# A graph kernel of two layers: one normalisation and one square move to ScalarE, two comparisons change form, and every engine's order is rewritten

## The chip, the cores and the metric

The kernel runs on one core of a Trainium2 chip. The time is device microseconds of that core for one launch, lower is better. The engines of the core work side by side, each through its own list of instructions in order, and meet only at semaphores: TensorE (PE for matmuls, PEld for its weight loads), VectorE (DVE), ScalarE (ACT), GpSimd (POOL) and SyncE (SP), which here only issues loads.

## What is computed

32 graphs of 256 nodes with 64 features. A three-layer graph convolution with an output projection is added to the input and normalised; then a PNA layer (mean, maximum, minimum and standard deviation over the neighbours, each also scaled by two functions of the log degree) is added and normalised again.

```python
h = relu(adj @ (h @ W + b))                      # three times, W0, W1, W2
x = layernorm(x + (h @ Wout + bout) * nodemask)
h_mod = concat(x_i, x_j) @ W_pre + b_pre         # = u_i + v_j
mean = sum_j adj * h_mod / max(deg, 1)
var  = relu(sum_j adj * h_mod**2 / max(deg, 1) - mean * mean)
mx, mn = max and min of h_mod over the neighbours (adj > 0)
m = concat(mean, mx, mn, sqrt(var + eps))
x = layernorm(x + concat(x, m, m * amp, m * att) @ W_post + b_post)
```

## The kernel before

**Stages.** A graph passes through some five turns of one long, unrolled pipeline. Its first turn has the transposed adjacency matrix, the first graph layer and the bookkeeping that sorts the nodes by their number of neighbours (`count`, `rank`, `sum_places`, `turn_perm`, `number`). The second has the other graph layers (`agg1`, `msg_2`, `agg2`, `out_mm`) and the first normalisation's statistics; the third `turn_x1` and `uv`, which give u and v; then `sum_neighbours`, with the degree and the two moments in one product; and the maxima in fourteen slots: slot k picks for each node its k-th neighbour with a 0/1 matrix (`onehot`), TensorE multiplies it with v in two half-precision parts (`vhi`, `vlo`), and VectorE reduces PSUM to the best so far. Since few nodes have many neighbours, slot k covers only the first CAPS[k] sorted nodes. The work of the slots is packed into seven units, `slots(b, 0)` to `slots(b, 6)`, taken by `take_best`, in two PSUM banks. The last turn transposes everything (`turn_best`, `turn_ms`) and does the projection (`finish`), `combine` and the second normalisation.

**Turns.** `every_turn` calls for t from -1 to 37 the function `opening` (t < 4), `turn` or `closing` (t from 30) of each engine. Each of these functions is a list written by hand: which step of which graph comes next on that engine. Graph t starts while graph t - 4 ends, so that one turn holds the work of about one graph. Steps of several graphs meet in the buffers, and each step waits on semaphores for its inputs and for free space. Nothing else sets an order: what stands in the list waits for what stands before it.

**What the change touches.** The onehot matrices of slots 4 and up are made by `match_onehots` (L1512): one TENSOR_TENSOR compares the codes with a table of slot numbers, a group of slots at a time (GROUPS). Slots 0 to 3 are made by `make_onehots` (L1498): a TENSOR_SCALAR compares with a constant. The first normalisation is `norm1` on VectorE (L1481), (y - mean) * rs. The second one is done on ScalarE already, as a copy with scale rs and bias -mean * rs (`norm2`, L1123), with the bias from `shift2` (L1488). The squared mean of v is `square_q1` on POOL (L1927), followed by vb = q2 - q1^2 (L1930). ScalarE loads a table of functions where it passes from Sqrt to Ln and back (L1081, L1045), once in two turns for each.

On TensorE the names are `turn_adj` L486, `agg0` L499, `h1` L507, `msg_1` L515, `agg1` L524, `msg_2` L531, `agg2` L539, `out_mm` L548 and L549, `count` L560, `rank` L571, `sum_places` L580, `turn_perm` L591, `number` L606, `turn_x1` L619, `uv` L632, `sum_neighbours` L645, the slots L667 (vhi) and L668 (vlo), `turn_best` L683, `turn_ms` L700 to L705, `finish` L715 and L716. Each f32 product is two instructions in the trace for each one of the program, each with its own weight load. The operand named first after "out<-in" in these rows may be either; shapes are given as stationary and moving.

Of the kernel before, what the change touches and what calls it, by code (L numbers as in the profile page):

```python
# [6 lines left out]
def gcn_pna_program(nc, x, adj, nodemask, W0, b0, W1, b1, W2, b2, Wout, bout,  # L7
# [4 lines left out]
    ALU = mybir.AluOpType  # L12
# [10 lines left out]
    GROUPS = ((4, 5), (5, 6), (6, 8), (8, 14))  # L23
# [24 lines left out]
    with ctx:  # L48
# [63 lines left out]
        rs1 = sb("rs1", [P, NH])  # L112
        x1 = sb("x1", [P, 2, NH, P])
# [118 lines left out]
        x1_ready = sem("x1_ready")  # L232
        x1_turned = sem("x1_turned")
# [199 lines left out]
        def _(pe):  # L433
# [285 lines left out]
            def opening(t):  # L719
                if live(t - 2):  # L720
                    out_mm(t - 2, 1)
                if live(t - 1):
                    turn_perm(t - 1)
                if live(t):
                    turn_adj(t)
                    if first(t):
                        keep_busy(6, pS[0])
                if first(t - 2):
                    turn_shift()
                if live(t - 3):  # L730
                    sum_neighbours(t - 3)
                if live(t - 1):
                    number(t - 1)
                    agg1(t - 1)
                if live(t - 3):
                    slots(t - 3, 0)
                    slots(t - 3, 1)
                if live(t):
                    agg0(t)
                if live(t - 3):  # L740
                    slots(t - 3, 2)
                if live(t - 1):
                    msg_2(t - 1)
                if live(t):
                    count(t)
                    rank(t)
                    if first(t):
                        keep_busy(2, pS[0])
                if live(t - 2):
                    turn_x1(t - 2)  # L750
                if first(t):
                    turn_mask()
                if live(t - 3):
                    slots(t - 3, 3)
                    slots(t - 3, 4)
                if live(t):
                    h1(t)
# [6 lines left out]
                if live(t - 2):  # L764
                    uv(t - 2)
                if first(t - 1):
                    sum_squares()
                if live(t):
                    msg_1(t)
                if live(t - 1):  # L770
                    out_mm(t - 1, 0)

            def turn(t):
                if live(t - 2):
                    out_mm(t - 2, 1)
                if live(t - 1):
                    turn_perm(t - 1)
                if live(t - 4):
                    slots(t - 4, 5)
# [1268 lines left out]
```

## Time and profile before

| | us |
|---|---|
| median of 3 runs | 440.37 (439.84 to 440.48) |
| the profiled execution | 439.93 |
| its span, first to last instruction | 438.1 |
| PE busy, PEld busy | 423.8, 385.0 |
| DVE busy | 403.2 |
| ACT busy | 355.9 |
| POOL busy | 234.4 |

The profiled execution stands 0.44 us under the median; 1.8 us of its time lie outside the span. A matmul's record begins where the matmul begins and ends by a model, and the next one begins long before that end. So for TensorE the distance from one start to the next is what counts, and a merged row of n instructions spans n - 1 such distances and one full duration.

### The profile page before, as it was taken

The page shows a single profiled execution, that of the slowest core. Times are in us where ns is not written, and L with a number is a line of the kernel's source. Part 1 is how long each engine was busy: PE and PEld are TensorE (multiplying, and loading weights), DVE is VectorE, ACT ScalarE, POOL GpSimd, SP SyncE. Part 2 cuts the span into 40 slices and gives each one's busy share as a digit, 9 for nine tenths or more (in the row PEclk, how much of TensorE's full clock was granted, in tenths as well). Part 3 has the DMA queues.
Part 4 walks back from the last instruction along what each step waited for, and adds up shares of the span by engine and source line. Part 5 has one row for each costly group of instructions (what it writes and reads, how often), then busy time and mean ns, then how long its engine had stood idle before and what let it go on. Part 6 is the DMA issues. An engine that isn't in the chain of part 4 may idle for free. (4 is left out here: it accounts for less than half of the span.)

```text
span 438.1 us, 14473 instructions
## 1 busy us (share of the span) xinstructions
PE 423.8 (97%) x4028; PEld 385.0 (88%) x4028; DVE 403.2 (92%) x1679; ACT 355.9 (81%) x1140; POOL 234.4 (53%) x549
## 2 busy tenths in 40 slices
PE   8999999999999999999999999999999999999881
PEld 6899999999999999999999999999999999998661
DVE  4799999999999999999999999999999999999950
ACT  3668789798888979888897988889798888979672
POOL 4056556555555565655456554655655465656631
PEclk9999999999999999999999999999999999999997
DMA  4211111011111101111110111111011110000000
GB/s 125 79 32 33 32 33 36 17 31 38 37 37 33 37 15 32 38 38 38 31 39 14 32 37 38 40 31 32 20 31 39 39 38 8 7 9 8 9 7 23
DMA packets 28249, 14.20 MB, mean 32 GB/s; under 512 B 19333, under 2 KB 28166, under 8 KB 28166
## 3 DMA queue, kind: packets, MB, share of 16 engines
q1 hardware_dynamic: 18630, 10.80, 8.9%
q10 hardware_dynamic: 9536, 2.42, 2.3%
q8 instruction: 37, 0.61, 0.6%
q14 instruction: 46, 0.38, 0.3%
HBM read 11.12 MB, written 2.10 MB: 30 GB/s over the span
## 5 line engine op out<-in xcount | busy, mean ns | idle before, releaser
L1524 DVE TENSOR_REDUCE best<-pS 128x32 f32<-128x256 f32 (+10 forms) x352 | 152.2, 469 | 4.3 <-PE pS L668 4.2
L667 PE MATMUL pS<-onehot,vhi 128*128 128x252 f16 (+8 forms) x704 | 112.8, 233 | 0.8 <-DVE best L1524 0.7
L668 PE MATMUL pS<-onehot,vlo 128*128 128x252 f16 (+8 forms) x704 | 112.6, 232 | 0.0
L667 PEld LDWEIGHTS pS<-onehot,vhi 128*128 128x128 f16 x704 | 66.5, 97 | 4.4 <-DVE best L1524 1.8
L668 PEld LDWEIGHTS pS<-onehot,vlo 128*128 128x128 f16 x704 | 66.2, 97 | 3.7
L1512 DVE TENSOR_TENSOR onehot<-code,numbers 128x480 f16<-128x480 f16 (+2 forms) x128 | 56.5, 457 | 0.0
L1913 POOL TENSOR_TENSOR ratio<-deg,rdeg 128x2 f32<-128x2 f32 x32 | 6.7, 208 | 58.7 <-DVE rdeg L1543 58.7
L1886 POOL TENSOR_TENSOR vfull<-vv,shift 128x128 f32<-128x128 f32 x32 | 14.6, 456 | 41.7 <-ACT vv L1024 25.0
L645 PE MATMUL pU<-vv,adjT 128*128 128x129 f32 x256 | 35.8, 282 | 0.0
L524 PE MATMUL pG<-adjT,msg 128*128 128x256 f32 x128 | 34.7, 393 | 0.0
L715 PE MATMUL pC<-Wst,msmx 128*128 128x192 f32 x128 | 33.6, 345 | 0.9 <-ACT msmx L1090 0.9
L1498 DVE TENSOR_SCALAR onehot<-code 128x512 f16<-128x512 f16 x128 | 34.4, 308 | 0.0
L1956 POOL TENSOR_TENSOR za<-scaled 128x128 f32<-128x128 f32 x32 | 14.6, 455 | 35.9 <-ACT scaled L1102 35.9
L539 PE MATMUL pG<-adjT,msg 128*128 128x256 f32 x128 | 33.1, 381 | 0.0
L499 PE MATMUL pG<-adjT,xa 128*65 128x256 f32 x128 | 32.8, 378 | 0.3 <-ACT adjT L956 0.3
L716 PE MATMUL pC<-Wmx,msmx 128*128 128x192 f32 x128 | 31.2, 326 | 0.0
L645 PEld LDWEIGHTS pU<-vv,adjT 128*128 128x128 f32 x256 | 31.0, 191 | 0.0
L1938 POOL TENSOR_TENSOR ms<-ru,q 128x128 f32<-128x128 f32 x32 | 14.9, 464 | 26.9 <-ACT ru L1063 26.9
L1950 POOL TENSOR_TENSOR var<-su,vb 128x128 f32<-128x128 f32 x32 | 21.6, 674 | 9.2 <-ACT su L1071 5.7
L632 PE MATMUL pU<-Wuv,x1T 65*128 65x192 f32 x128 | 26.4, 328 | 0.0
L1016 ACT ACTIVATE x1T<-pU 65x256 f32<-65x256 f32 x32 | 12.2, 380 | 16.8 <-PE pU L619 15.6
L1123 ACT ACTIVATE zo<-z,nb,rs 128x64 f32<-128x64 f32 x64 | 25.2, 458 | 0.4 <-DVE nb L1488 0.4
(176 smaller groups left out, 1373.3 us busy)
## 6 DMA issues: line engine op xcount, KB each, us to landing
adjn<-in_adj_dram SPq DMA_DIRECT2D x32, 256.0 KB, 2.7
xa<-in_x_dram SPq DMA_DIRECT2D x32, 64.0 KB, 2.0
out_dram<-zo ACTq DMA_DIRECT2D x32, 64.0 KB, 1.7
bias<-in_L_gnn_b_dram ACTq DMA_DIRECT2D x2, 64.0 KB, 3.3
Wst<-in_L_gnn_W_post_dram SPq DMA_DIRECT2D x2, 48.0 KB
Wmx<-in_L_gnn_W_post_dram SPq DMA_DIRECT2D x2, 48.0 KB
W1s<-in_L_gnn_W_dram ACTq DMA_DIRECT2D x1, 64.0 KB, 2.8
W2s<-in_L_gnn_W_dram ACTq DMA_DIRECT2D x1, 64.0 KB, 3.3
```

The costliest lines, as they stand in the source:

```text
L499: ins = mm(pG1[0:D + 1, 0:N], xa[:, xat, mh, :], adjT[:, at, mh, :], start=(mh == 0), stop=(mh == 1))
L524: ins = mm(pG2[:, 0:N], msg1[:, mh, :], adjT[:, at, mh, :], start=(mh == 0), stop=(mh == 1))
L539: ins = mm(pG2[:, 0:N], msg2[:, mh, :], adjT[:, at, mh, :], start=(mh == 0), stop=(mh == 1))
L632: ins = mm(pU_uv[:, nh, :], x1T[:, xt, nh * P:(nh + 1) * P], Wuv[:, :, :].rearrange("k a b -> k (a b)"), start=True, stop=True)
L645: ins = mm(pU_s[:, nh, :], adjT[:, at, mh, nh * P:(nh + 1) * P], vv[:, mh, :], start=(mh == 0), stop=(mh == 1))
L667: mm(dst, vhi[:, par, h, :], oh, start=True, stop=False)
L668: ins = mm(dst, vlo[:, par, h, :], oh, start=False, stop=True)
L715: mm(pC_y[:, nh, :], msmx[:, 0, n], Wst[:, :, :].rearrange("k a b -> k (a b)"), start=True, stop=False)
L716: ins = mm(pC_y[:, nh, :], msmx[:, 1, n], Wmx[:, :, :].rearrange("k a b -> k (a b)"), start=False, stop=True)
L1498: v.tensor_scalar(onehot[:, par, k, :, :, 0:c], code[:, cat, :, :].rearrange("p h (k c) -> p h k c", k=NH)[:, :, :, 0:c], float(RANK0 + k ...
L1512: v.tensor_tensor(dst, codes.to_broadcast([P, z - a, NH * NH, c]), numbers[group][:, :, :, :], ALU.is_equal)\
L1524: v.tensor_reduce(best1[:, par, :, c0:c1], pS[bank_of(b, u)][:, at:at + w].rearrange("p (k n c) -> p n c k", n=NH, c=c1 - c0), AX, ALU.max ...
```

## The change

ScalarE gets two steps. `norm1` leaves VectorE, where `shift1` makes the bias -mean * rs instead, and becomes two ScalarE copies with scale and bias. The square of `square_q1` leaves POOL; POOL keeps the subtraction as `spread_q1`. The onehots of slots 4 and 5 are made by `make_onehots`, with a constant each, not by a table; GROUPS loses two entries. All the lists are rewritten, with the same steps of the same graphs:

- TensorE: the turn's boundary moves, so that a turn begins with `agg1`. From there on the cyclic order differs too: `slots` 0 stands a turn's end earlier, ahead of `agg1`; `turn_x1` follows `agg0`; `rank` and `h1` come after `out_mm`, both halves of which now follow `finish`; `sum_places` precedes `uv`; `sum_neighbours` follows `rank`; `msg_1` follows `turn_perm`.
- ScalarE: `copy_code`, `copy_best` and `sd_2` move past the turn's end; `norm1` closes the turn; `high_part`, `relu1` and `copy_ranks` come late.
- VectorE and POOL: new lists to match. POOL's `opening` is empty and its indices are larger by one or two, but a list has no clock: its steps keep nearly the same sequence, with `signed_u` after `combine`, `low` and `ratios`.

```diff
-    GROUPS = ((4, 5), (5, 6), (6, 8), (8, 14))
+    GROUPS = ((6, 8), (8, 14))
...
+            def norm1(b, par=None):
+                par = spot(b, 2, par)
+                act.wait_ge(nb1_ready, b + 1)
+                act.wait_ge(y_ready, 2 * b + 2)
+                act.wait_ge(x1_turned, past(b - 1))
+                for h in range(NH):
+                    af(x1[:, par, h, 0:D], y[:, h, :], ACT.Identity, bias=nb1[:, h:h + 1], scale=rs1[:, h:h + 1])\
+                        .then_inc(x1_ready, 1)
...
+            def square_q1(b):
+                act.wait_ge(q_ready, 2 * b + 2)
+                act.wait_ge(vb_ready, past(b))
+                af(q1sq[:, :, :], q[:, :, 0:D], ACT.Square).then_inc(q1sq_ready, 1)
...
-                for h in range(NH):
-                    v.tensor_scalar(x1[:, par, h, 0:D], y[:, h, :], mv1[:, h, 0:1], rs1[:, h:h + 1], ALU.subtract,
-                                    ALU.mult).then_inc(x1_ready, 1)
+                dve.wait_ge(x1_ready, past(2 * b))
+                v.scalar_tensor_tensor(out=nb1[:, :], in0=mv1[:, :, 0], scalar=-1.0, in1=rs1[:, :], op0=ALU.mult,
+                                       op1=ALU.mult).then_inc(nb1_ready, 1)
...
-            def square_q1(b):
+            def spread_q1(b):
                 pool.wait_ge(q_ready, 2 * b + 2)
-                g.tensor_tensor(q1sq[:, :, :], q[:, :, 0:D], q[:, :, 0:D], ALU.mult).then_inc(q1sq_ready, 1)
...
+                    make_onehots(t - 1, [4, 5])
```

TensorE in a full turn, from `agg2` on, before: `uv` (L632) stands behind `agg2` (L539), `h1` (L507) behind `uv`, and `finish` (L715) behind the last matmul of a unit of slots.

```order
L539 MATMUL pG<-adjT,msg 128x256 x2
L632 MATMUL pU<-Wuv,x1T 128x192 x2
L507 MATMUL pG<-aggT,W0b 128x256
L580 MATMUL pR<-sel,upto 128x32
L581 MATMUL pR<-sel,ones 128x32
...
L668 MATMUL pS<-onehot,vlo 128x80
L715 MATMUL pC<-Wst,msmx 128x192
L716 MATMUL pC<-Wmx,msmx 128x192
...
L548 MATMUL pG<-Wouts,hT 128x64
L549 MATMUL pG<-boutp,oneb 128x64
L667 MATMUL pS<-onehot,vhi 128x240
```

The same place after the change.

```order
L541 MATMUL pG<-adjT,msg 128x256 x2
L582 MATMUL pR<-sel,upto 128x32
L583 MATMUL pR<-sel,ones 128x32
L634 MATMUL pU<-Wuv,x1T 128x192 x2
L717 MATMUL pC<-Wst,msmx 128x192
L718 MATMUL pC<-Wmx,msmx 128x192
...
L550 MATMUL pG<-Wouts,hT 128x64
L551 MATMUL pG<-boutp,oneb 128x64
L550 MATMUL pG<-Wouts,hT 128x64
L551 MATMUL pG<-boutp,oneb 128x64
L509 MATMUL pG<-aggT,W0b 128x256
L573 MATMUL pT<-tri,maskT 128x128 x4
```

`uv` now stands behind the two short matmuls of `sum_places`, `finish` behind `uv`, and the second `out_mm` and `h1` each behind the single short bf16 matmul of an `out_mm`.

ScalarE around the end of a turn, before: from the `std` of one graph to the start of the next turn (`relu2`, L972).

```order
L1078 ACTIVATE var<-var 128x128
L1081 ACT_TABLE_LOAD
L1081 ACTIVATE ms<-var,epsvar 128x2x64
L991 ACTIVATE permT<-pR 128x256
L1009 ACTIVATE sd<-mv,epscol 128x2
L956 ACTIVATE adjT<-pT 128x512
L1001 ACTIVATE code<-pC 128x512
L1109 ACTIVATE sd<-mv,epscol 128x2
L1115 ACTIVATE besthi<-pR 128x256
L972 ACTIVATE hT<-pG 128x256
L1055 ACTIVATE q<-pU,rdeg 128x128 x2
```

The same place after the change, of a turn without a table load there.

```order
L992 ACTIVATE coden<-pT 128x512
L1155 DMA out_dram<-zo 128x2x64
L1017 ACTIVATE sd<-mv,epscol 128x2
L1102 ACTIVATE var<-var 128x128
L1105 ACTIVATE ms<-var,epsvar 128x2x64
L999 ACTIVATE permT<-pR 128x256
L964 ACTIVATE adjT<-pT 128x512
L1026 ACTIVATE x<-y,nb,rs 128x64 x2
L1073 ACTIVATE q<-pU,rdeg 128x128 x2
L1133 ACTIVATE sd<-mv,epscol 128x2
L1139 ACTIVATE besthi<-pR 128x256
L980 ACTIVATE hT<-pG 128x256
```

The two copies of `norm1` (L1026) are new ahead of `scale_q` (L1073), and the copy of the codes has left the place between the adjacency copy and `copy_best`.

## Rows read from the trace of the kernel before

**Rows 1.** Page, busy time: engine, us, share of the span, instructions.

```profile
PE 423.8 (97%) x4028; PEld 385.0 (88%) x4028; DVE 403.2 (92%) x1679; ACT 355.9 (81%) x1140; POOL 234.4 (53%) x549
```

**Rows 2.** Timeline of PE, first and 28th `turn_best`: start, us of the merged row.

```profile
36.09 0.38 PE L683 MATMUL pR<-ident,best 128*128 128x128 f32 x2
...
382.76 0.38 PE L683 MATMUL pR<-ident,best 128*128 128x128 f32 x2
```

**Rows 3.** Waits from 58 to 380 us, longest first: total us, times, longest.

```profile
POOL ratio L1913 <- DVE rdeg L1543: 49.7, 25, 2.0
...
DVE hits L1424 <- PE pR L581: 3.4, 12, 0.3
```

**Rows 4.** Busy us (instructions) by engine in two single turns.

```profile
203.01:215.85 12.84, 12.84 (x125) 11.83 (x124) 12.52 (x54) 9.78 (x35) 6.97 (x16) 1.00 0.12 32
344.25:357.10 12.85, 12.85 (x126) 11.84 (x125) 12.59 (x51) 12.22 (x38) 7.20 (x17) 1.00 0.12 33
```

**Rows 5.** Timeline of PE in a full turn: start, us of the merged row.

```profile
202.09 1.08 PE L524 MATMUL pG<-adjT,msg 128*128 128x256 f32 x4
...
207.19 1.03 PE L539 MATMUL pG<-adjT,msg 128*128 128x256 f32 x4
208.05 0.82 PE L632 MATMUL pU<-Wuv,x1T 65*128 65x192 f32 x4
208.70 0.59 PE L507 MATMUL pG<-aggT,W0b 65*128 65x256 f32 x2
...
209.71 0.56 PE L715 MATMUL pC<-Wst,msmx 128*128 128x192 f32 x2
...
210.43 0.49 PE L715 MATMUL pC<-Wst,msmx 128*128 128x192 f32 x2
...
211.69 0.62 PE L515 MATMUL pG<-W1s,hT 128*128 128x128 f32 x4
```

**Rows 6.** Timeline of PE in the fill, where other steps stand side by side.

```profile
12.94 0.65 PE L507 MATMUL pG<-aggT,W0b 65*128 65x256 f32 x2
...
21.18 0.90 PE L632 MATMUL pU<-Wuv,x1T 65*128 65x192 f32 x4
...
22.36 0.33 PE L548 MATMUL pG<-Wouts,hT 128*128 128x64 f32 x2
...
22.56 0.41 PE L548 MATMUL pG<-Wouts,hT 128*128 128x64 f32 x2
```

**Rows 7.** Weight loads, the whole run: busy us, mean ns of one.

```profile
L667 PEld LDWEIGHTS pS<-onehot,vhi 128*128 128x128 f16 x704 | 66.5, 97 | 4.4 <-DVE best L1524 1.8 <-issue 0.2
...
L507 PEld LDWEIGHTS pG<-aggT,W0b 65*128 65x128 f32 x64 | 11.0, 190 | 0.1
```

**Rows 8.** DVE groups from 87.45 to 344.25 us (20 turns): busy us, mean ns.

```profile
L1498 DVE TENSOR_SCALAR onehot<-code 128x512 f16<-128x512 f16 x80 | 20.6, 297 | 0.0
...
L1481 DVE TENSOR_SCALAR x<-y,mv,rs 128x64 f32<-128x64 f32 x40 | 14.7, 410 | 0.0
...
L1512 DVE TENSOR_TENSOR onehot<-code,numbers 128x352 f16<-128x352 f16 x20 | 11.9, 595 | 0.0
L1512 DVE TENSOR_TENSOR onehot<-code,numbers 128x448 f16<-128x448 f16 x20 | 9.6, 478 | 0.0
...
L1488 DVE SCALAR_TENSOR_TENSOR nb<-mv,rs 128x2 f32<-128x2 f32 x20 | 5.7, 286 | 0.0
```

**Rows 9.** ACT groups, the whole run: busy us, mean ns.

```profile
L1123 ACT ACTIVATE zo<-z,nb,rs 128x64 f32<-128x64 f32 x64 | 25.2, 458 | 0.4 <-DVE nb L1488 0.4
...
L1078 ACT ACTIVATE var<-var 128x128 f32<-128x128 f32 x32 | 10.7, 334 | 0.0
```

**Rows 10.** Busy us by engine, as rows 4, in three turns of the drain.

```profile
395.30:405.40 10.10, 9.66 (x91) 8.32 (x89) 9.60 (x35) 9.54 (x31) 7.17 (x17) 1.00 0.04 9
405.40:414.70 9.30, 8.01 (x76) 6.58 (x76) 9.17 (x35) 6.68 (x27) 6.64 (x17) 1.00 0.05 10
414.70:424.00 9.30, 7.92 (x80) 6.42 (x79) 6.54 (x28) 7.81 (x22) 4.81 (x13) 1.00 0.04 10
```

More of the change, by code:

```diff
@@ L876, in closing @@
                     uv(t - 2)
-                if live(t - 3):
-                    if t - 3 == B - 1:
-                        keep_busy(2, pG1)
-                    slots(t - 3, 3)
+                if live(t):
+                    sum_places(t)
+                if live(t - 1):
+                    agg2(t - 1)
                 if live(t - 4):
@@ L888, in closing @@
                     slots(t - 3, 4)
+                if live(t + 1):
+                    turn_adj(t + 1)
+                if live(t - 2):
+                    sum_neighbours(t - 2)
+                if live(t - 3):
+                    if t - 3 == B - 1:
+                        keep_busy(2, pG1)
+                    slots(t - 3, 5)
                 if live(t):
+                    turn_perm(t)
                     msg_1(t)
-                if live(t - 1):
-                    out_mm(t - 1, 0)
+                if live(t - 3):
+                    if t - 3 == B - 1:
+                        keep_busy(2, pG1)
+                    slots(t - 3, 6)
+                if live(t):
+                    number(t)
+                if live(t - 2):
+                    slots(t - 2, 0)
             def sum_over():
@@ L1133, in opening, with turn @@
             def opening(t):
+                if live(t - 3):
+                    scale_q(t - 3)
                 if live(t - 1):
                     relu2(t - 1)
+                if live(t):
+                    copy_agg0(t)
+                if live(t - 3):
+                    square_q1(t - 3)
+                    scale_u(t - 3)
+                if live(t - 2):
+                    copy_x1T(t - 2)
+                if first(t - 1):
+                    get_shift()
+                if live(t):
+                    relu1(t)
+                if live(t - 2):
+                    v_parts(t - 2)
+                if live(t - 1):
+                    relu3(t - 1)
+                if live(t - 3) and (t - 3) % 2 == 1:
+                    log_deg(t - 3, 2, slice(0, 2))
+                if live(t - 3):
+                    scale_uc(t - 3)
+                if live(t):
+                    copy_ranks(t)
+                if live(t - 2):
+                    high_part(t - 2)
+                if live(t - 3):
+                    std(t - 3)
+                if live(t - 1):
+                    copy_code(t - 1)
+                if live(t):
+                    copy_permT(t)
+                if live(t - 1):
+                    sd_1(t - 1)
+                if live(t + 1):
+                    copy_adjT(t + 1)
+                if live(t - 1):
+                    norm1(t - 1)
+            def turn(t):
                 if live(t - 3):
                     scale_q(t - 3)
+                if live(t - 5):
+                    sd_2(t - 5)
+                if live(t - 4):
+                    copy_best(t - 4)
+                if live(t - 1):
+                    relu2(t - 1)
+                    copy_code(t - 1)
+                if live(t - 3):
+                    square_q1(t - 3)
                     scale_u(t - 3)
```

724 lines of the change are left out of this document (331 added, 393 removed).

## The prediction, before the result was known

> **What bounds the kernel now.** I read the busy shares first. PE has 97%, DVE 92%, ACT 81% [rows 1], so two engines could be the bound and the shares don't settle it. Next I looked at the distance of one turn from the next: 27 turns lie between `turn_best` at 36.09 and at 382.76 [rows 2], which is 346.67 / 27 = 12.84 us a turn. Then the waits between 58 and 380 us [rows 3]: TensorE is nowhere the one that waits. VectorE waits for TensorE (3.4 us in 12 times for `sum_places`), ScalarE and POOL wait for others, PE for nobody. In a single turn PE's records fill 12.84 us, DVE is busy for 12.5 [rows 4]. So in the full turns TensorE works through its own list and 12.84 us is the length of that list. Work taken off VectorE there frees nothing; only a shorter list of TensorE would, or a wait that arises.
>
> The list's length isn't only its products. The same product takes a different time by what stands ahead of it. An f32 product of 4 x 256 columns takes 1.08 us in `agg1`, behind matmuls of 128 columns in half precision, and 1.03 in `agg2`, behind 252 columns [rows 5]. `finish` begins with 0.56 behind a slot's 80 columns, and its next pair takes 0.49 behind f32 [rows 5]. `uv` takes 0.82 behind f32 [rows 5] and 0.90 behind the 32-column matmuls of `sum_places` in the fill [rows 6]. `h1` takes 0.59 behind f32 [rows 5] and 0.65 behind `rank` [rows 6]. `out_mm` takes 0.33 behind an f32 product and 0.41 behind the single bf16 matmul of the other half [rows 6]. I read it so: a load of 128 f32 columns is recorded with 190 ns, a half-precision one with 97 [rows 7]; it runs beside the matmul ahead of it, and what sticks out behind a short matmul is paid by TensorE. The prices are then 0.08 us behind 32 columns or one bf16 matmul of 64, 0.07 behind 80 or 88, 0.05 behind 128, 0.02 behind 240, nothing behind f32.
>
> **The change, part by part.**
>
> TensorE's list in a full turn has the same products, with other neighbours:
> - `uv` goes from behind `agg2` to behind `sum_places`: +0.08.
> - The second `out_mm` goes from behind `msg_1` to behind the bf16 matmul of the first: +0.08.
> - `h1` goes from behind `uv` to behind a bf16 matmul: the nearest row is that second `out_mm`, +0.08 (at least 0.06, the row behind `rank`).
> - `msg_1` goes from behind 240 columns of slots to behind `turn_perm`, 128 columns in half precision: +0.03 to +0.05; I take 0.05.
> - `msg_2` goes from behind `rank` to behind 80 columns of slots: +0.02.
> - `finish` goes from behind a slot to behind `uv`: -0.07.
> - `sum_neighbours` goes from behind 88 columns to behind `rank`: -0.02. `agg1` stays behind short half-precision matmuls: 0. The few others come to 0.01 and less.
>
> That is +0.22 us a turn, 13.06 after 12.84. Over the 27 turns of rows 2 it is +5.9; the next turn has the same steps in `closing`, +0.2. Sum +6.1, from +4.9 (0.18 a turn) to +7.
>
> VectorE loses `norm1`, two of 410 ns, and gets `shift1`, as L1488, 286 ns [rows 8]. The comparison of 352 elements took 595 and that of 448 took 478; in the form with a constant 512 elements take 297 [rows 8], so both together save at least 0.48. Together 0.82 - 0.29 + 0.48 = 1.0 us a turn off VectorE. In the full turns this is worth 0: TensorE is the cover of all of it, and VectorE will wait more for TensorE's results. The spread of `norm1` (two instructions of 64 elements) against its small size suggests that it waits for something shared: 410 ns is more than the 297 for eight times the elements. The Trainium skill (SBUF — State Buffer, "SBUF: two separate sides") has VectorE and GpSimd arbitrate for one pair of ports by an exclusive lock, so that `norm1` and `square_q1` leaving would shorten what stays, too; by that rule another few tenths a turn go from VectorE, and the sum for the full turns stays the same.
>
> ScalarE gets `norm1`, priced as the second normalisation's copies, two of 458 ns, and the square, nearest row L1078 with the same 128x128 elements, 334 ns [rows 9]: +1.25 us of busy time, less in distance since the records overlap. Its turns have 9.8 us and, with both table loads, 12.2 [rows 4]: mean 11.0, after it 12.2 of 13.06. It fits in the mean. In the turns with table loads it is 13.4 of overlapped busy time, more than a turn, and half a microsecond has to be caught up in the next one. Does TensorE feel it? The three results of that stretch are the copy of the adjacency matrix, x1 and q. Behind `norm1` at the end of the turn come `scale_q`, `sd_2`, `copy_best`, `relu2`. On TensorE `msg_2` wants `relu2` only behind `turn_best`, two units of slots, `agg0`, `turn_x1` and a third unit, about 2.7 us after `agg1` has ended (0.86 for `agg0`, the distance from 207.19 to 208.05 of an `agg2` of the same columns [rows 5], and by estimate from columns 1.4 for the units and 0.4 for the two transposes); `turn_x1` wants x1 2.9 us into the turn. ScalarE's stretch from `norm1` to `relu2` is about 0.7 + 0.5 + 0.2 + 0.3 + 0.3 = 2 us. So I take 0, with bounds 0 and +0.5 a pair of turns, +7 in all.
>
> The new waits: `norm1` waits for `nb1_ready`, which VectorE gives behind `add_bias1`, late in the turn. Queued behind it on ScalarE are the four steps just named. POOL's subtraction now waits for ScalarE's square; queued behind it are `mean_of` and with it uc, which `scale_uc` wants some 3 us later. POOL has 7 of 12.84 us [rows 4]. 0 for both.
>
> The drain. Three turns there take 10.1, 9.3 and 9.3 us, and in the first two VectorE has 9.60 and 9.17 busy while TensorE has fallen to 8.0 in the second [rows 10]: there VectorE is the bound and its 1.0 us counts. What is late next is TensorE, busy for 9.66 of the first one's 10.1 and for 8.01 of the second one's 9.3. I take -0.6 for the first and -1.0 for the second. The third is a chain over several engines; unit 0 of the last graph's slots is now done a turn ahead of units 1 to 6, worth about one unit's reduction, -0.5. Together -2.1, from -3 to 0. The last 14 us behind 424.0 are one graph's chain with the same steps: 0.
>
> The fill, up to 36.09 us [rows 2]. Unit 0 of the first graph's slots moves ahead of `number` and `agg1`, which is 0.4 us of TensorE's work placed where it waited before; `scale_weights` moves to the end of VectorE's first turn, where it may wait for its loads, `split_bout` a turn later. I take -0.5, from -1 to +1.
>
> Sum: 439.93 + 6.1 - 2.1 - 0.5 = 443.4 against the profiled execution. This stood 0.44 under the median of 440.37; with half of that I say 443.6 us.
>
> **The rivals.**
> 1. The neighbours cost nothing in the new order, since what I read as loads that stick out is a wait that just moves. For it: the load's share isn't shown as idle time anywhere. Against it: the same product differs by its predecessor in the fill as well, where the rest of the order is another [rows 6]. Then only fill and drain remain: 439.9 - 2.6 = 437.3, and with a third of the price still paid 439.3. Chance 0.13.
> 2. VectorE is the bound, and TensorE's 97% is only overlap. The Trainium skill (Perfetto Trace Analysis, "Identifying the Most-Contended Engine") judges TensorE by its weight loads' share and not by its matmuls'. By that rule, PEld with 88% stands behind DVE with 92% [rows 1]. As a mechanism here: each turn would shorten by VectorE's 1.0 us until TensorE's bare products stop it, some 0.4 us lower: -0.4 x 27 - 2.6 = -13, 426.5. Against it: TensorE never waits for VectorE in 25 turns [rows 3]. Chance 0.03.
> 3. The other side again, and worse: ScalarE in the turns with table loads takes the place of the bound. If half a microsecond per pair of turns reaches TensorE, through `relu2` or the adjacency copy, it is 13 x 0.5 = +6.5, 450; with a part of it 446 to 450. It decides once ScalarE's stretch from `norm1` to `relu2` exceeds some 3.5 us into the turn. Chance 0.15.
> 4. The drain and the fill give their most (-4) and the neighbours their least (+4.9): 440.8, within 0.2% (0.9 us, about what a measurement of this kernel can tell from no change) of before. Chance 0.10.
> 5. The forecast: slower, 441.5 to 445.5, likeliest 443.6. Chance 0.59.
>
> **How the numbers follow.** Slower by over 0.2%: 0.59 + 0.15 = 0.74. Within 0.2%: 0.10 and a part of rival 1, together 0.12. Faster: 0.14. The range leaves out rival 2, most of rival 1 and the far end of rival 3: 439.5 to 448.5.
>
> **What would show it.** Right: 27 distances of `turn_best` of 13.06 us, no wait of PE between 58 and 380 us, `uv` merged at 0.90 and the second `out_mm` at 0.41 in every full turn, `finish`'s first pair at 0.49, DVE near 11.5 of 13.06 with idle time that `yout`, `counts` and the slots end, drain turns under 9.5. Rival 1: 12.84 again. Rival 3: distances that alternate by pairs, and PE waiting for ACT hT or adjT. Wrong altogether: a turn under 12.8, which would mean that TensorE's list has time in it that I haven't seen.

## The result, and the profile after: 3.7% slower

| | before | after |
|---|---|---|
| median, us | 440.17 (439.84 to 440.48) | 456.35 (455.81 to 456.75) |
| ratio | | 1.0367, 95% interval 1.0349 to 1.0385 |
| profiled span | 438.1 | 454.2 |

The prediction said 443.6, range 439.5 to 448.5. The direction was right, the size was not: +16.2 us where +3.2 was forecast. The page after, busy time, which answers to [rows 1]:

```profile
PE 432.4 (95%) x4028; PEld 388.1 (85%) x4028; DVE 383.0 (84%) x1647; ACT 380.6 (84%) x1236; POOL 204.7 (45%) x515
```

VectorE lost 20 us of busy time and the kernel got longer. I first cut the span at `turn_best` (now L685), as in [rows 2]. The timeline of PE has the first one, three in a row from the middle, and the 26th to 28th and the last:

```profile
37.63 0.38 PE L685 MATMUL pR<-ident,best 128*128 128x128 f32 x2
...
222.49 0.38 PE L685 MATMUL pR<-ident,best 128*128 128x128 f32 x2
235.68 0.33 PE L685 MATMUL pR<-ident,best 128*128 128x128 f32 x1
248.79 0.38 PE L685 MATMUL pR<-ident,best 128*128 128x128 f32 x2
...
367.54 0.33 PE L685 MATMUL pR<-ident,best 128*128 128x128 f32 x1
381.14 0.38 PE L685 MATMUL pR<-ident,best 128*128 128x128 f32 x2
395.22 0.38 PE L685 MATMUL pR<-ident,best 128*128 128x128 f32 x2
...
438.29 0.33 PE L685 MATMUL pR<-ident,best 128*128 128x128 f32 x1 [0.16 <-DVE best L1558]
```

| stretch | before | after | difference | forecast |
|---|---|---|---|---|
| fill, to the first `turn_best` | 36.1 | 37.6 | +1.5 | -0.5 |
| 25 full turns | 321.0 | 329.9 | +8.9 | +5.5 |
| two turns on | 25.7 | 27.7 | +2.0 | +0.4 |
| the last four turns (drain) | 41.2 | 43.1 | +1.9 | -1.9 |
| tail behind the last `turn_best` | 14.1 | 15.9 | +1.8 | 0 |

The full turns are no longer alike. They alternate, mostly 13.27 and 13.12, where before all were 12.84. In the kernel before TensorE waited for nobody between 58 and 380 us. The waits between 58 and 390 us say that it now waits for VectorE in every second turn, and VectorE for ScalarE:

```profile
DVE rs L1503 <- ACT sd L1017: 6.1, 12, 0.5
...
PEld pR L685 <- DVE best L1558: 5.3, 12, 0.6
```

One such place, followed over the three engines. ScalarE's timeline (start, length), up to `sd_1`:

```profile
205.90 1.28 ACT L1017 ACT_TABLE_LOAD   x1
207.20 0.30 ACT L1017 ACTIVATE sd<-mv,epscol 128x2 f32<-128x2 f32 x1
```

VectorE's, where `inverse_sd1` waits for it, and `add_bias1` and the last unit of reductions (L1558) stand behind:

```profile
207.53 0.17 DVE L1503 RECIPROCAL rs<-sd 128x2 f32<-128x2 f32 x1 [0.51 <-ACT sd L1017]
207.61 0.42 DVE L1409 TENSOR_TENSOR msg<-pG,bias 128x256 f32<-128x256 f32 x1
...
208.64 1.30 DVE L1558 TENSOR_REDUCE best<-pS 128x16 f32<-128x288 f32 x4
```

and TensorE's, where `agg1` is followed by a late `turn_best`:

```profile
208.23 1.08 PE L526 MATMUL pG<-adjT,msg 128*128 128x256 f32 x4
209.37 0.44 PE L685 MATMUL pR<-ident,best 128*128 128x128 f32 x2
```

ScalarE has gone through the logarithm and back to Sqrt. The first step that needs the Sqrt table is now `sd_1` (before, it was `std`, which stands ahead of it), so the reload of 1.28 us lies directly in the chain statistics, `sd_1`, `inverse_sd1`, last reductions, `turn_best`. The reductions don't use the result of `inverse_sd1`; they wait because they stand behind it in VectorE's list. Of the four reductions merged from 208.64 the first two are the last unit, the others belong to the next graph, and `turn_best` starts at 209.37. In the turns without a table load TensorE has no such wait.

The neighbours, for comparison with [rows 5] and [rows 6], in a full turn of PE's timeline after:

```profile
372.99 0.90 PE L634 MATMUL pU<-Wuv,x1T 65*128 65x192 f32 x4
373.73 0.49 PE L717 MATMUL pC<-Wst,msmx 128*128 128x192 f32 x2
...
375.23 0.41 PE L550 MATMUL pG<-Wouts,hT 128*128 128x64 f32 x2
...
375.51 0.67 PE L509 MATMUL pG<-aggT,W0b 65*128 65x256 f32 x2
...
377.74 0.66 PE L517 MATMUL pG<-W1s,hT 128*128 128x128 f32 x4
```

`uv` 0.90 after 0.82, the second `out_mm` 0.41, `h1` 0.67 after 0.59, `msg_1` 0.66 after 0.62, `finish` 0.49 after 0.56: each within 0.01 of its price. Two things make the turn longer, then, and the experiments have to size them apart.

### The profile page after: what moved, and what is told of

The parts are those of the page before. It is cut to its first block, busy times and chain, and to the rows that moved or that the text cites. A ratio compares the mean times of both kernels' runs of the same rounds, so it can differ in the third digit from the quotient of the medians.

```text
span 454.2 us, 14535 instructions
## 1 busy us (share of the span) xinstructions
PE 432.4 (95%) x4028; PEld 388.1 (85%) x4028; DVE 383.0 (84%) x1647; ACT 380.6 (84%) x1236; POOL 204.7 (45%) x515
## 4 chain that ended last, share of the span: by engine, by line
PE 80%; issue 7%; ACT 5%; DVE 4%; ACTq 1%; DMA 1%; SPq 1%; POOL 1%; DVEq 0%; POOLq 0%
PE pS L669 9%; PE pS L670 9%; PE pG L541 6%; PE pG L501 6%; PE pU L634 5%; PE pC L717 5%; PE pG L526 5%; PE pC L718 5%; PE pU L647 5%; PE pG L533 4%; PE pG L509 3%; PE pG L517 2%; ACT scaled L1126 2%; PE pT L488 2%; PE pC L702 2%
## 5 line engine op out<-in xcount | busy, mean ns | idle before, releaser
L1558 DVE TENSOR_REDUCE best<-pS 128x32 f32<-128x256 f32 (+10 forms) x352 | 152.7, 473 | 9.4 <-PE pS L670 9.1
L1532 DVE TENSOR_SCALAR onehot<-code 128x512 f16<-128x512 f16 (+1 forms) x192 | 58.6, 346 | 0.0
L1958 POOL TENSOR_TENSOR vb<-q,q1sq 128x128 f32<-128x128 f32 x32 | 15.3, 478 | 86.1 <-issue 84.9
L717 PE MATMUL pC<-Wst,msmx 128*128 128x192 f32 x128 | 31.6, 328 | 1.8 <-ACT msmx L1114 1.6
L1113 ACT ACTIVATE msmx<-pC 128x256 f32<-128x256 f32 x32 | 12.2, 383 | 21.1 <-PE pC L707 21.0
L634 PE MATMUL pU<-Wuv,x1T 65*128 65x192 f32 x128 | 28.4, 344 | 0.0
L1473 DVE TENSOR_SCALAR perm<-places,pos 128x128 f16<-128x128 f16 x64 | 24.1, 417 | 1.3 <-DVE pos L1464 0.3
L1026 ACT ACTIVATE x<-y,nb,rs 128x64 f32<-128x64 f32 x64 | 24.4, 432 | 0.6 <-DVE nb L1515 0.6
L717 PEld LDWEIGHTS pC<-Wst,msmx 128*128 128x128 f32 x128 | 22.4, 190 | 2.9 <-ACT msmx L1114 2.8
```

Of the source, the lines that this page charges most:

```text
L634: ins = mm(pU_uv[:, nh, :], x1T[:, xt, nh * P:(nh + 1) * P], Wuv[:, :, :].rearrange("k a b -> k (a b)"), start=True, stop=True)
L717: mm(pC_y[:, nh, :], msmx[:, 0, n], Wst[:, :, :].rearrange("k a b -> k (a b)"), start=True, stop=False)
L1532: v.tensor_scalar(onehot[:, par, k, :, :, 0:c], code[:, cat, :, :].rearrange("p h (k c) -> p h k c", k=NH)[:, :, :, 0:c], float(RANK0 + k ...
L1558: v.tensor_reduce(best1[:, par, :, c0:c1], pS[bank_of(b, u)][:, at:at + w].rearrange("p (k n c) -> p n c k", n=NH, c=c1 - c0), AX, ALU.max ...
```

## The experiments

The theories. A: the new order lengthens TensorE's list by exposed weight loads (13.06 us a turn) and puts `sd_1`'s table load into a chain that ends at `turn_best`. B: the operations moved to ScalarE cost by themselves, whatever the order. In the names of the variants, `noln` stands for no logarithm.

**Operations and orders apart.** `ops_only` has the lists of before and the operations of after; ScalarE's `norm1` stands behind `scale_q`, `square_q1`, `log_deg` and `copy_agg0`:

```diff
+                if live(t - 2):
+                    norm1(t - 2)
...
-                    match_onehots(t - 2, 0)
+                    make_onehots(t - 2, [4])
```

> The lists of before on all four engines, with the changed operations in them: norm1 as two copies on ScalarE (ahead of copy_x1T, a turn later than in the changed kernel), the square on ScalarE behind scale_q, slots 4 and 5 with constants. Theory A (what costs is the order of TensorE's list, and the place of sd_1 behind the reload of the Sqrt table): the turns of TensorE stay at 12.84 us, the time is 438 to 441 us; a few tenths may go in the drain since VectorE has 1 us less a turn. Theory B (what costs is the work given to ScalarE, 1.25 us a turn): turns of 13.0 to 13.2, distances that alternate with the table loads, 446 to 452 us.

Measured: 459.32 us, ratio 1.0442 (1.0418 to 1.0465). Both theories missed. The turns alternate between 12.84 and 13.81:

```profile
223.54 0.38 PE L685 MATMUL pR<-ident,best 128*128 128x128 f32 x2
237.36 0.38 PE L685 MATMUL pR<-ident,best 128*128 128x128 f32 x2
250.20 0.38 PE L685 MATMUL pR<-ident,best 128*128 128x128 f32 x2
```

with this wait, in every second turn:

```profile
PEld pU L621 <- ACT x L1020: 12.6, 13, 1.4
```

TensorE's `turn_x1` waits for the normalised x, which I had put behind the logarithm and its table load. The turns without a load are 12.84 to the hundredth: the extra work on ScalarE costs nothing there. `ops_early` moves `norm1` ahead of the load:

```diff
                     scale_q(t - 3)
                     square_q1(t - 3)
+                if live(t - 2):
+                    norm1(t - 2)
                 if live(t - 3) and (t - 3) % 2 == 1:
                     log_deg(t - 3, 2, slice(0, 2))
                 if live(t):
                     copy_agg0(t)
-                if live(t - 2):
-                    norm1(t - 2)
```

> As ops_only, with one difference: ScalarE's norm1 stands ahead of the logarithm and its table load, not behind them. In ops_only TensorE waited in every second turn for the normalised x (13.81 us against 12.84). If the price of the moved operations is only that they stand behind a table load on an engine that others wait for, all turns are 12.84 now and the time is 437 to 441 us. If the 1.25 us more on ScalarE is itself too much for its turns with table loads, they stay longer than 12.84 by some tenths: 442 to 448 us.

Measured: 448.97 us, 1.0202 (1.0188 to 1.0216). Ten us less for one step's place, but still 12.84 and 13.31. Now the next step behind the load is late, the copy of x1T, and `uv` waits for it:

```profile
PEld pU L634 <- ACT x1T L1028: 7.3, 12, 0.6
```

`early_noln` takes the table loads away:

```diff
-                af(lg[:, which, :], deg[:, which, :], ACT.Ln, bias=1.0).then_inc(lg_ready, graphs)
+                af(lg[:, which, :], deg[:, which, :], ACT.Identity, bias=1.0).then_inc(lg_ready, graphs)
```

> As ops_early (the lists of before, the moved operations, norm1 ahead of the logarithm), with the logarithm replaced by a copy plus one, so that ScalarE never changes its table; the degree scalers are then other numbers. ops_early had 12.84 and 13.31 us in turn; in the long turns TensorE's uv waited for ScalarE's copy of x1T. If ScalarE's extra work costs only where it meets a table load, all turns are 12.84 now: 12 x 0.47 and about 1 us in the drain less than 449.0, so 442 to 443.5 us. If the work costs by itself, turns over 12.84 stay.

Measured: 441.10 us, 1.0022 (1.0012 to 1.0031), all full turns 12.84. So theory B holds only in this form, in the lists of before: 1.25 us more on ScalarE is free in a full turn without a table load, and costs 0.5 to 1.0 us in a turn with one.

`orders_only` is the reverse, the lists of after with the operations of before:

```diff
-                    shift1(t - 1)
+                    norm1(t - 1)
...
-                    make_onehots(t - 1, [4, 5])
+                    match_onehots(t - 1, 0)
+                    match_onehots(t - 1, 1)
```

> The lists of the changed kernel with the operations of before: norm1 on VectorE where shift1 stands, the square on POOL, slots 4 and 5 by the table. Theory A (orders): TensorE's turns are at least as long as in the changed kernel, 13.12 to 13.3, and the time is 455 us or more; VectorE has 1 us a turn more, so the wait of turn_best for the last reductions grows, up to 460 to 465 us. Theory B (the operations): the time falls back to 440 to 446 us.

Measured: 465.41 us, 1.0566 (1.0548 to 1.0584), as theory A said (455 or more; the upper end of 465 that it named is passed by 0.4). In the new order TensorE waits for VectorE's last reductions in nearly every turn:

```profile
PEld pR L683 <- DVE best L1530: 12.9, 24, 0.8
```

| | operations of before | operations of after |
|---|---|---|
| lists of before | 440.2 | 449.0 (459.3 with `norm1` behind the load) |
| lists of after | 465.4 | 456.35 |

The two parts depend on each other: in the new lists the three changed operations together save 9 us, since there VectorE is in the chain; in the old lists they cost 9. Which of the three saves how much in the new lists was not measured.

**The table load in the new order.** `after_noln` makes the same edit of the logarithm in the changed kernel, `before_noln` in the kernel before.

> The changed kernel with the logarithm of the degree replaced by a copy plus one, so that ScalarE never changes its table; the degree scalers are then other numbers, nothing else is left out. If the turns of 13.27 us come from sd_1 standing behind the reload of the Sqrt table, all full turns are 13.12, the waits of TensorE for the last reductions and of VectorE for sd_1 between 58 and 390 us are gone, the turn of 14.08 us at 381 loses its wait of 0.9 us, and the tail behind the last turn_best loses about 0.5: 13 x 0.15 + 0.9 + 1 + 0.5 = 4 to 5 us less than the changed kernel, 451.5 to 452.5. If the 13.27 has another cause, the time stays at 456.

> The kernel before with the logarithm of the degree replaced by a copy plus one, so that ScalarE never changes its table; the degree scalers are then other numbers, nothing else is left out. If the table loads were hidden behind TensorE's list in the kernel before and only the new order lays them open, the turns stay at 12.84 us and only the drain may gain, up to 2 us: 438 to 440.2 us. If table loads cost in any order, the time falls by 4 to 5 us as in the changed kernel: 435 to 436 us.

Measured: `after_noln` 450.87 us, 1.0232 (1.0215 to 1.0249), which is 5.5 us less than the changed kernel (three of its four executions have the lower clock in the drain that is told under `after_swap`; the fourth took 449.8). All full turns are equal:

```profile
220.27 0.38 PE L685 MATMUL pR<-ident,best 128*128 128x128 f32 x2
233.33 0.38 PE L685 MATMUL pR<-ident,best 128*128 128x128 f32 x2
246.39 0.38 PE L685 MATMUL pR<-ident,best 128*128 128x128 f32 x2
```

That is 13.06, and not the 13.12 that I expected: the wait cost 0.27 us for each pair of turns (26.39 after 26.12), in both of its turns. And 13.06 is the prediction's length of TensorE's list. `before_noln`: 439.47 us, 0.9986 (0.9976 to 0.9995), its turns 12.84. In the old order the table loads were hidden in the full turns; the last turn of the drain is 8.5 us where it was 9.2. One behaviour of the chip beside it: the Trainium skill (ScalarE: Activation LUTs, "What ACT_TABLE_LOAD costs") gives 1283 ns for the load, which the 1.28 here matches, and a further drain of about 1380 ns for every switch. In this trace the load starts at 205.90, 0.02 us behind the end of the copy ahead of it, and `sd_1` starts at 207.20, 1.30 us behind the load's start. So nothing of such a drain shows on either side; the measurement decides.

`after_swap` keeps the logarithm and puts other work into the wait:

```diff
+                if live(t):
+                    add_bias1(t)
                 if live(t - 1):
                     inverse_sd1(t - 1)
-                if live(t):
-                    add_bias1(t)
```

> The changed kernel with two steps of VectorE's full turn swapped: add_bias1 goes ahead of inverse_sd1, which is the step that waits for ScalarE's sd_1 behind the reload of the Sqrt table. If that wait is what makes TensorE's turns longer than 13.06 (over the last reductions, which stand behind it on VectorE, to turn_best), 0.3 to 0.4 us of useful work now lies in the wait, and most of the 0.27 us for each pair of turns goes: pairs of 26.12 to 26.2 after 26.39, 2.5 to 3.4 us in all, 453 to 454 us. If the reload acts in another way (ScalarE late everywhere), pairs stay at 26.4 and the time at 456.

Measured: 454.01 us, 1.0299 (1.0282 to 1.0316), 2.3 us less than the changed kernel. Of its 25 full turns 21 are 13.06, and together they take 3.0 us less than in the changed kernel:

```profile
142.61 0.38 PE L685 MATMUL pR<-ident,best 128*128 128x128 f32 x2
155.67 0.38 PE L685 MATMUL pR<-ident,best 128*128 128x128 f32 x2
168.73 0.38 PE L685 MATMUL pR<-ident,best 128*128 128x128 f32 x2
```

So the wait goes over VectorE's list, by the step that stands first behind it. A part of the gain is lost again, because the last turn of the drain took 10.3 us where it took 8.7 in the changed kernel. The windows of that turn, here,

```profile
427.00:437.10 10.10, 8.27 (x66) 6.54 (x63) 5.35 (x20) 7.25 (x20) 3.72 (x9) 0.83 0.03 8
```

and in the changed kernel,

```profile
429.60:438.30 8.70, 6.86 (x68) 5.52 (x66) 5.62 (x20) 6.58 (x20) 3.73 (x9) 1.00 0.04 9
```

differ in the granted clock, 0.83 against 1.00: for a part of the turn TensorE ran at 1.2 instead of 2.4 GHz. Two of the five executions of `after_swap` have a higher mean clock, 0.992 and 0.995 after 0.988 and 0.989, and take 452.7 us, not 454.0 to 454.5. `after_noln` has the same 0.83 in its last drain turn, behind one in which TensorE was busy for 8.0 of 10.3 us; the changed kernel had 8.0 of 10.3 there too and kept its clock. So the clock alone can make a drain turn 1.6 us longer, and small differences of these turns prove little.

**The neighbours.** `after_mended` changes three neighbours in the changed kernel's full turn (`out_both` issues both f32 products of `out_mm`, then both bf16 ones):

```diff
+                if live(t):
+                    sum_places(t)
                 if live(t - 1):
                     agg2(t - 1)
-                if live(t):
-                    sum_places(t)
                 if live(t - 2):
                     uv(t - 2)
+                if live(t):
+                    h1(t)
...
-                    out_mm(t - 1, 1)
-                    out_mm(t - 1, 0)
-                if live(t):
-                    h1(t)
+                    out_both(t - 1)
```

> The changed kernel with three neighbours of TensorE's full turn mended and nothing else: sum_places goes ahead of agg2, so that uv stands behind agg2 and h1 behind uv; the two halves of out_mm run as f32, f32, bf16, bf16, so that no f32 load stands behind a short bf16 matmul. Neighbour theory: uv, h1 and the second out_mm lose 0.08 us each, 0.24 a turn, turns of 12.88 and 13.03 after 13.12 and 13.27, 25 to 26 turns, 6 us: 450 to 451 us. Rival (the lengthening is a wait that moves): 456 us, with the same 13.2 a turn.

Measured: 460.41 us, 1.0462 (1.0444 to 1.0479), 4 us more than the changed kernel, with turns of 13.03 and 13.74. Neither theory. The likely reason, which no run here separates: `h1` ahead of `finish`, and both f32 halves of `out_mm` ahead of the bf16 ones, make `out_mm` later, and `out_mm` is where that same chain begins. In one turn its first bf16 matmul starts 8.3 us behind `turn_best`, and 7.65 in the changed kernel. `add_x` (L1438) waits for `out_mm` in every turn, 19.9 us in all where it was 5.8 in the changed kernel, and `turn_best` waits for the reductions:

```profile
DVE y L1438 <- PE pG L561: 19.9, 25, 0.9
...
PEld pR L695 <- DVE best L1568: 9.1, 24, 0.7
```

`noln_mended` takes the table loads away and leaves `h1` in its place:

```diff
+                if live(t):
+                    sum_places(t)
                 if live(t - 1):
                     agg2(t - 1)
-                if live(t):
-                    sum_places(t)
...
-                    out_mm(t - 1, 1)
-                    out_mm(t - 1, 0)
+                    out_both(t - 1)
```

> The changed kernel without table loads (its logarithm is a copy plus one, so the degree scalers are other numbers), with two neighbours of TensorE's full turn mended and every step else in its place: sum_places ahead of agg2, so that uv stands behind agg2, and out_mm as f32, f32, bf16, bf16. Without table loads the full turn was 13.06 us. Neighbour theory: uv and the second out_mm lose 0.08 each: 12.90 in every turn, about 446.7 us. Rival (a chain over other engines, from out_mm over the statistics to turn_best, has no slack left and sets the turn): over 12.95, with VectorE's last reductions waited for by TensorE in every turn.

Measured: 448.90 us, 1.0194 (1.0178 to 1.0209), turns of 13.03. TensorE waits for nobody there, so the rival is out, but so is my 12.90. The timeline of PE shows where the two prices were lost:

```profile
224.40 1.11 PE L541 MATMUL pG<-adjT,msg 128*128 128x256 f32 x4
225.34 0.81 PE L644 MATMUL pU<-Wuv,x1T 65*128 65x192 f32 x4
...
227.30 0.55 PE L559 MATMUL pG<-Wouts,hT 128*128 128x64 f32 x4
227.69 0.22 PE L561 MATMUL pG<-boutp,oneb 96*128 96x64 bf16 x2
```

`uv` fell from 0.90 to 0.81, and `agg2`, which now stands behind the 32 columns, rose from 1.04 to 1.11. The two halves of `out_mm` take 0.45 from their start to the start of `h1`, and took 0.48 in `after_noln`. I read it as above: a second f32 load behind an f32 matmul of only 64 columns sticks out as well, which contradicts the prediction's price of nothing behind f32. The edit had moved the exposed loads, not removed them.

`before_plus` is the clean test, in the kernel before:

```diff
+                if live(t):
+                    turn_adj(t)
                 if live(t - 3):
                     sum_neighbours(t - 3)
-                if live(t):
-                    turn_adj(t)
                 if live(t - 1):
-                    number(t - 1)
                     agg1(t - 1)
+                    number(t - 1)
...
                     agg0(t)
-                    rank(t)
                 if live(t - 1):
                     msg_2(t - 1)
                 if live(t):
                     count(t)
+                    rank(t)
```

> The kernel before with other neighbours in TensorE's full turn and nothing else: turn_adj and sum_neighbours change places, agg1 goes ahead of number, msg_2 ahead of rank, count ahead of rank. By the prices of the prediction sum_neighbours loses 0.07 (and turn_adj gets 0.02), agg1 0.05, msg_2 0.05, turn_ms 0.02: 0.17 to 0.19 a turn, turns of 12.65 to 12.67 us, some 26 turns, 435.3 to 436 us. Rival (no such price, or another engine's chain is as long as TensorE's list and takes over at once): 12.84 a turn, 440 us.

Measured: 437.04 us, 0.9930 (0.9917 to 0.9944). Eight of 25 full turns are 12.65 to 12.67, as priced, the others mostly 12.76 to 12.82, with a new wait of TensorE for VectorE's `select_keys`:

```profile
PEld pR L580 <- DVE sel L1418: 4.1, 12, 0.4
```

Once TensorE's list was 0.18 shorter, VectorE (12.5 us busy of 12.84 in [rows 4]) was there at once, as `plus_slots` confirms. It adds the one part of the change that only takes work away:

```diff
-    GROUPS = ((4, 5), (5, 6), (6, 8), (8, 14))
+    GROUPS = ((6, 8), (8, 14))
...
-                    match_onehots(t - 2, 0)
+                    make_onehots(t - 2, [4])
```

> The kernel before_plus (the kernel before with better neighbours on TensorE, 437.0 us, turns of 12.66 but for every second one, which is 12.76 and later 12.82) with one part of the change: the onehots of slots 4 and 5 made with constants, in their old places, which takes 0.48 us a turn off VectorE. If VectorE has become as long as TensorE's list in before_plus (it is TensorE that waits there for select_keys), all turns are 12.66 now and the drain, where VectorE is the bound, gains a little: 434.5 to 436 us. If the longer turns have another cause, 437.

Measured: 435.82 us, 0.9898 (0.9883 to 0.9913), 20 of 25 full turns 12.66:

```profile
239.58 0.28 PE L683 MATMUL pR<-ident,best 128*128 128x128 f32 x1
252.24 0.28 PE L683 MATMUL pR<-ident,best 128*128 128x128 f32 x1
264.90 0.28 PE L683 MATMUL pR<-ident,best 128*128 128x128 f32 x1
```

This is the version that beats both kernels, by 4.5 and 20.5 us; `before_plus` is 3 us ahead of the kernel before. `slots_only` makes the second of its two edits alone.

> The kernel before with one part of the change alone: the onehots of slots 4 and 5 are made with constants, in their old places; 0.48 us a turn less on VectorE. With TensorE's list as the bound of the full turns these stay at 12.84 us, and only the first turns of the drain, where VectorE was the bound, can gain, 0 to 0.5 us each: 439.2 to 440.2 us. If VectorE were part of the bound in the full turns, they would get shorter than 12.84: under 438 us.

Measured: 439.88 us, 0.9992 (0.9983 to 1.0001), full turns 12.84. Half a microsecond a turn less on VectorE is worth nothing while TensorE's list is the longer one, and 1.2 us of 437 once it is not.

**The ends.** `after_ends` edits fill (`opening` of TensorE), drain (`closing` of POOL) and tail (VectorE) of the changed kernel:

```diff
+                if live(t):
+                    h1(t)
                 if first(t):
                     turn_mask()
-                if live(t):
-                    h1(t)
...
+                if live(t - 4):
+                    low(t - 4)
                 if live(t - 6):
                     combine(t - 6)
-                if live(t - 4):
-                    low(t - 4)
...
-            every_turn(opening, turn, closing, {B + 2: find_excess, B + 4: copy_flag})
+            every_turn(opening, turn, closing, {B + 2: find_excess, B + 3: copy_flag})
```

> The changed kernel with three edits at its ends, each in a stretch of its own: turn_mask behind h1 in the first turn (fill); POOL's low ahead of combine in the closing turns (drain); the copy of the overflow flag one turn earlier, ahead of the last normalisation on VectorE (the very end). Theory: the first turn_best comes 0.9 to 1.3 us earlier (37.6 before that), since TensorE no longer waits for the load of the node mask ahead of h1; the turns from 408 to 438 get 0.3 to 0.6 us shorter each where TensorE waits for vlo; the flag gives up to 1.2 us at the end. Together 2 to 4 us, 452.5 to 454.5. If these orders don't matter, 456.

Measured: 455.60 us, 1.0344 (1.0328 to 1.0360); the changed kernel lies at 1.0367 (1.0349 to 1.0385), so the intervals overlap and the sum of the three is not told from nothing. The fill theory is out. The first `turn_best` comes at 37.84, not earlier than before the edit (37.63). Without the mask ahead of it `h1` waits for ScalarE's copy instead and starts at 8.06, against 8.13 in the changed kernel:

```profile
8.06 0.67 PE L509 MATMUL pG<-aggT,W0b 65*128 65x256 f32 x2 [0.48 <-ACT aggT L969]
8.66 0.28 PE L465 MATMUL pC<-ident,maskrows 64*128 64x64 f32 x1
```

The four drain turns got longer, 44.5 after 43.1, with a granted clock of 0.85 in one of them, which spoils the comparison: whether POOL's order matters stays open. The tail was 14.9 after 15.9, but in `noln_mended`, whose flag is where the change put it, the tail is 14.9 too. The part that the flag can touch is told better: from the start of the last output copies (`zo`) to the end it is 5.0 us in `after_ends`, 4.8 to 5.1 in the kernels with the lists of before, and 5.3 to 6.2 in the changed kernel and the variants that keep its end (6.1 in the changed kernel itself). So the flag's place costs 0.3 to 1.2 us.

## Why the prediction was wrong, by its own steps

By its stretches the prediction had +3.5 us in the profiled execution, and +16.1 came. Of the 12.6 us between them 3.4 lie in the 25 full turns, 1.6 in the next two, 3.8 in the drain, 2.0 in the fill and 1.8 in the tail. The steps that failed are ScalarE's table load, taken as 0, and the three ends; the price of the neighbours was right.

- **TensorE's list is the bound, 12.84 a turn: right.** `slots_only` and `before_noln` keep 12.84, and `before_plus` shortens it with TensorE's list alone.
- **The neighbours, +0.22 a turn: right to the hundredth,** 13.06 in every full turn of `after_noln`. Over the 25 turns up to 367.5 that is +5.5 of the +8.9. What the working missed is that a short f32 matmul exposes a load too. The order of the change doesn't meet that case, but `noln_mended` does: 13.03 where the prices gave 12.90.
- **VectorE's 1.0 us less, worth 0 in full turns: right of the sum, wrong of the reason.** Measured over 25 turns VectorE went from 312.80 to 295.01 us, 0.71 a turn. In the kernel before TensorE covered it. In the new order it was not free: `orders_only`, with the operations of before, is 9 us longer, and TensorE waits there for VectorE in nearly every turn. I had priced each edit against the old order and never asked whether the new lists left VectorE the same slack.
- **ScalarE, +1.25 us, taken as 0 with up to +0.5 a pair of turns: this is the term that failed in the full turns.** It measured +0.27 a pair, 3.4 us over 25 turns, inside the bound and not at the value taken. The sum of busy time was right (mean under the turn). The place was wrong: I followed the stretch from `norm1` to `relu2`, and the load is paid at `sd_1`, ahead of `norm1`, by the steps that are queued behind its consumer on VectorE. The order fence of the ScalarE part in the text ahead shows `sd_1` ahead of `std` in the new list; I showed a turn without a table load, and did not ask which step would carry the load in the other one.
- **New waits of `norm1` and of POOL's subtraction, 0: not contradicted in the full turns.** TensorE waits for neither there.
- **Two turns on, +0.4 where +2.0 was measured.** One of them took 14.08, and 12.95 in `after_noln`: the same table load again, 1.1 us, through `sd_1` and `add_bias1` to `agg1`, which waited 0.9 (393.77 in the trace). The turn of 13.60 ahead of it holds 0.48 of slots 1, which `closing` has ahead of `turn_best`.
- **The drain, -2.1 (-1.9 with its first turn's neighbours): wrong in sign, +1.9.** VectorE's saving was counted as if VectorE were the bound there, and the table load was not counted. The saving is worth little: `slots_only`, with half a microsecond a turn less on VectorE, has 10.06 and 9.22 in the two turns that were 10.17 and 9.32, and 41.1 in all against 41.2. The table load costs 1.1: the turn of 11.28 is 10.18 in `after_noln`. The turn behind it is 1.0 us longer than before with or without table loads. The moved operations lengthen the drain in the old lists too: the same four turns are 12.62, 11.07, 9.46 and 10.35 in `ops_early`, 43.5 against 41.2 before, all at a granted clock of 1.00, and 42.1 in all in `early_noln`. How much of the rest belongs to which step of `closing` stays open.
- **The tail, 0: +1.8.** 1.2 of it lies behind the start of the last output copies, where 0.3 to 1.2 is the place of the flag's copy, which now stands behind VectorE's last normalisation step. The other 0.5 lies ahead of them and stays open: a Sqrt reload of 1.28 us at 437.5 has moved next to the last `turn_best`, but `after_noln`, without it, still has a tail of 15.7.
- **The fill, -0.5: +1.5.** Unit 0 of the next graph now stands ahead of the first `turn_best`, 0.42 us of work inside the stretch (366.07 to 366.49 in a full turn) that I had credited with a gain. The rest is not the mask's load, and stays open; some 0.3 either way is spread, as variants with the fill of before have their first `turn_best` at 36.0 to 36.6.
- **Rivals.** Rival 3 had the right engine, the right sign of alternation and the wrong step; it named `relu2` and the adjacency copy. Rivals 1 and 2 are out: neighbours cost as priced, and VectorE alone was not the bound. Rival 4 is out too, since drain and fill lost time. By the rule of the Trainium skill that rival 2 rested on (Perfetto Trace Analysis, "Identifying the Most-Contended Engine") VectorE was the most contended engine before; taking half a microsecond a turn off it alone gave 0.9992 (0.9983 to 1.0001).

## What to carry to other kernels

Where an engine changes its table every second turn, look at the first step behind each change in the new order, not at the engine's sum: the whole load falls on that step, and whoever is queued behind its consumer on the next engine pays. An order can be priced by its neighbours: 13.06 and 12.66 us came out as forecast. But the third such forecast, 12.90, came out as 13.03, because a short block exposes one load wherever it stands. So count the places where an f32 product stands behind a short matmul; only fewer of them help, not moving them. After shortening the bound, expect the second engine to be there at once, and only then take work off it.

## What the runs showed of the hardware that I had not expected

The same comparison of 128x512 elements on VectorE took 297 ns in [rows 8] and 407 ns on average in the changed kernel. In one turn the pair for slots 2 and 3 and the pair for slots 0 and 1:

```profile
200.25 0.49 DVE L1532 TENSOR_SCALAR onehot<-code 128x512 f16<-128x512 f16 x2
...
204.98 0.98 DVE L1532 TENSOR_SCALAR onehot<-code 128x512 f16<-128x512 f16 x2
```

At the second place POOL works on 128x128 elements for nearly the whole pair. At the first it has only `amp` to do, 4 elements in 0.28 us:

```profile
199.49 0.45 POOL L1971 TENSOR_TENSOR uc<-us,cs 128x128 f32<-128x128 f32 x1
200.31 0.28 POOL L1951 TENSOR_TENSOR amp<-lg,per_log 128x4 f32<-128x4 f32 x1 [0.37 <-issue]
```

```profile
204.90 0.46 POOL L1984 TENSOR_TENSOR za<-scaled 128x128 f32<-128x128 f32 x1 [0.86 <-ACT scaled L1126]
205.31 0.51 POOL L1986 TENSOR_TENSOR zb<-scaled,xw 128x128 f32<-128x128 f32 x1
```

The pair took twice as long beside POOL's two additions, and so in every turn from 90 to 356 us: 0.97 or 0.98 there, 0.48 to 0.50 at the first place, where POOL is idle or has `amp`. But POOL at work is not enough. In the kernel before, at 153.97, a pair took 0.49 while POOL's subtraction (`vb`, L1930) ran beside it, and then it was the subtraction that was long, 0.95 where it takes 0.46 alone. So one of the two engines seems to wait for the other. By the rule that the prediction quoted (the Trainium skill, SBUF — State Buffer, "SBUF: two separate sides": an exclusive lock of a shared pair of ports) this is what one would see. No run here changed POOL's place alone, so the cause is argued and not shown. It would go with VectorE's 0.71: `norm1` against `shift1` (187 ns now) saves 0.63, slots 4 and 5 (255 and 244 ns now) save 0.57, and the four comparisons of slots 0 to 3, at 407 instead of 297, take 0.44 back, which makes 0.76, an estimate from mean durations.

And the clock at the end of the kernel: a granted 0.83 against 1.00 goes with a last drain turn that is 1.6 us longer in three of the variants (`after_swap`, `after_noln`, `noln_mended`).
